# Layer norm and attention: the bf16 rows of the layer norm are placed in the memory of the attention's result tiles

### Which function is being tuned?

```python
xn = _layernorm(x, axis=-1)                 # x: (8, 2048, 1024) fp32
s = _L0_attn_ref(xn, ...)                   # gated linear recurrence over time, 4 heads
g = _silu(_L0_ffn_ref(xn, ...))             # mixture of experts: 8 routed (top 2) and 1 shared
return x + s * g

def _L0_attn_ref(x, ...):                   # cut
    shifted = jnp.pad(x, ((0, 0), (1, 0), (0, 0)))[:, :T]
    delta = shifted - x
    z = jnp.tanh((x + delta * mu_x) @ W_x1.T).reshape(B, T, 5, lr)
    mus = jnp.einsum('blnr,dnr->blnd', z, W_x2.reshape(D, 5, lr)) + x_bias
    # r, w, k, v, g: five projections of x + delta * mus[i]
    def step(S, inp):                       # scanned over T
        kv = k_t[..., :, None] * v_t[..., None, :]
        o_t = einsum('bhk,bhkv->bhv', q_t, S + u * kv)
        return exp(w_t)[..., None] * S + kv, o_t
    # group norm of o, times silu(g), then:
    return o @ W_o.T
```

### What does the change do?

The four `xb16` buffers (bf16, 128x1024) are no longer tiles of their own: they are views of the two fp32 result tiles `s_sb` of the attention, two in each. `s_sb` is now allocated first, and no tile of the attention's first steps shares its memory. The wait for the last four stores out of `xb16` is taken from VectorE's and ScalarE's way into the attention and stands in ScalarE's program ahead of the first write of `s_sb` (chunk 0). The wait that SyncE makes before it copies `xn_d` stays.

```diff
+        s_sb = [A.alloc32(D) for _ in range(2)]
+        xb16 = [View(s_sb[i // 2].h, s_sb[i // 2].off + i % 2 * D, (D,), BF16) for i in range(4)]
         xtile = [A.alloc32(D) for _ in range(4)]
-        xb16 = [A.alloc(D) for _ in range(4)]
         bst = [A.alloc32(2, 6) for _ in range(2)]
         mv = [A.alloc32(4) for _ in range(4)]
-        A.free(*xtile, *xb16, *bst, *mv)
+        A.free(*xtile, *bst, *mv)
...
-        s_sb = [A.alloc32(D) for _ in range(2)]
...
             phase_end(E, "ph_v", 1)
-            for i in range(NT - 4, NT):
-                E.wait_ge(S[f"d_xb{i % 4}"].h, S[f"d_xb{i % 4}"].at(i))
             E.wait_ge(S["d_wx"].h, S["d_wx"].at("all"))
...
             phase_end(E, "ph_a", 1)
-            for i in range(NT - 4, NT):
-                E.wait_ge(S[f"d_xb{i % 4}"].h, S[f"d_xb{i % 4}"].at(i))
             for kind, arg, b in walk(SCALAR_ORDER):
...
                     if c >= 2:
                         E.wait_ge(S[f"d_s{c % 2}"].h, S[f"d_s{c % 2}"].at(c - 2))
+                    elif c == 0:
+                        for i in range(NT - 4, NT):
+                            E.wait_ge(S[f"d_xb{i % 4}"].h, S[f"d_xb{i % 4}"].at(i))
                     E.wait_ge(S["t_s"].h, S["t_s"].at(c))
                     E.activation(s_sb[c % 2].ap(), ps[1][:, :], AF.Copy, scale=0.5)
```

### What did one profiled run look like?

One profiled execution on the slowest core, in us unless ns is written; L12 is line 12 of the kernel. 1 busy time (PEld: TensorE's weight loads), 2 busy tenths in 40 slices (PEclk: granted clock), 3 DMA queues, 4 the chain that ended last, 5 costly groups with the idle time before them and its releaser, 6 DMA issues.

```text
span 2621.0 us, 39620 instructions; the slowest of 8 cores (2591.1 to 2621.0 us)
## 1 busy us (share of the span) xinstructions
PE 2233.9 (85%) x15362; PEld 1462.3 (56%) x15362; DVE 628.2 (24%) x1084; ACT 733.8 (28%) x1507; POOL 828.6 (32%) x850
## 2 busy tenths in 40 slices
PE   2189999987999999989998989989999999999300
PEld 1155555545666666656665656657766656676100
DVE  3178888862000000000000000000000000000356
ACT  5146665543222222222111112212221112222001
POOL 1000000000310001545554545545555555553121
PEclk9989999987999999999999999999999999999655
DMA  8800370039620002989279891989559891110698
GB/s 214 142 9 17 81 137 26 17 76 173 194 81 17 33 17 52 181 143 212 44 137 170 148 159 49 166 142 218 89 106 201 138 168 49 27 25 17 191 321 273
DMA packets 152197, 305.43 MB, mean 117 GB/s; under 512 B 79606, under 2 KB 80422, under 8 KB 150160
## 3 DMA queue, kind: packets, MB, share of 16 engines
q0 software_dynamic: 117008, 187.34, 41.4%
q1 hardware_dynamic: 35008, 115.56, 14.1%
HBM read 905.54 MB, written 73.92 MB: 374 GB/s over the span
## 4 chain that ended last, share of the span: by engine, by line
PE 76%; DMA 15%; DVE 4%; issue 2%; ACT 2%; another core or an unknown queue 1%; POOL 0%; SPq 0%; DVEq 0%; ACTq 0%; POOLq 0%
PE ps L788 31%; PE ps L766 29%; DMA arena<-wall,arena 6%; DMA out<-arena 3%; PE ps L638 3%; PE ps L707 3%; PE ps L542 2%; DMA arena<-x 2%; DMA xn_d<-arena 2%; PE ps L588 1%; DMA arena<-s_scr 1%; PE ps L662 1%; PE ps L573 1%; PE ps L575 1%
## 5 line engine op out<-in xcount | busy, mean ns | idle before, releaser
L521 POOL DMA_INDIRECT arena<-wall,arena x736 | 728.0, 989 | 900.2 <-PE ps L766 483.1
L788 PE MATMUL ps<-arena 128*128 128x512 bf16 x3968 | 888.1, 384 | 41.0 <-DMA arena<-wall,arena 36.0
L766 PE MATMUL ps<-arena 128*128 128x256 bf16 x7936 | 877.6, 273 | 8.0 <-issue 6.3
L766 PEld LDWEIGHTS ps<-arena 128*128 128x128 bf16 x7936 | 776.7, 98 | 110.2 <-issue 13.2
L1332 ACT ACTIVATE arena<-ps,arena 128x256 bf16<-128x256 f32 x992 | 402.5, 475 | 1398.0 <-PE ps L766 1306.6
L788 PEld LDWEIGHTS ps<-arena 128*128 128x128 bf16 x3968 | 389.6, 99 | 517.1 <-issue 75.8
L1107 DVE COPY arena<-ps 128x512 f32<-128x512 f32 x124 | 77.0, 683 | 905.9 <-PE ps L788 848.2
L1097 DVE COPY arena<-ps 128x1024 bf16<-128x1024 bf16 x46 | 29.8, 687 | 782.5 <-PE ps L748 782.4
L447 POOL DMA_DIRECT2D arena<-wall x8 | 4.3, 552 | 556.3 <-PE ps L638 503.2
L638 PE MATMUL ps<-arena 128*128 128x512 bf16 x512 | 117.2, 379 | 1.4 <-DVE arena L871 1.1
L862 DVE TENSOR_TENSOR arena<-ps,arena 128x512 bf16<-128x512 f32 x160 | 104.5, 683 | 32.3 <-PE ps L588 30.8
(11 more groups left out here) (165 smaller groups left out, 1179.8 us busy)
## 6 DMA issues: line engine op xcount, KB each, us to landing
ys_d<-arena SPq DMA_DIRECT2D x46, 512.0 KB
arena<-x SPq DMA_DIRECT2D x32, 512.0 KB, 9.2
arena<-wall POOLq DMA_DIRECT2D x8, 2048.0 KB
arena<-xs_d SPq DMA_DIRECT2D x23, 512.0 KB
arena<-wall,arena POOLq DMA_INDIRECT x736
s_scr<-arena SPq DMA_DIRECT2D x16, 512.0 KB, 2.6
ysh_d<-arena SPq DMA_DIRECT2D x16, 512.0 KB
arena<-ysh_d SPq DMA_DIRECT2D x16, 512.0 KB, 9.6
```

The source lines that it names most:

```text
L521: E.indirect_dma_start(out=ring[q][:, a * 2048:(a + 1) * 2048], out_offset=None, in_=wrows, in_offset=rows(wrows, u32(idx_w)[:, k, q * NA ...
L766: ins = E.matmul(hbank(u)[:, f % 2 * G:f % 2 * G + G], w_[:, fi, c, :], rhs, start=(c == 0), stop=(c == NC_ - 1))
L788: ins = E.matmul(out, Hb[:, f, th * 128:(th + 1) * 128], w_[:, fi, dh * 512:(dh + 1) * 512], start=(f == 0 and kind == "D"), stop=(f == 31))
```

### How long did it take before?

| | |
|---|---|
| time, median of 3 runs | 2623.95 us (2621.27 to 2628.42) |
| the profiled execution's own time | 2622.57 us |
| its span, slowest core (core 3) | 2621.0 us |
| spans of the 8 cores | 2591.1 to 2621.0 us |
| busy: TensorE / VectorE / ScalarE / GpSimd | 85% / 24% / 28% / 32% of the span |
| chain that ended last | PE 76%, DMA 15%, VectorE 4%, issue 2%, ScalarE 2% |
| of it, DMA `xn_d<-arena` | 2% |

### Did it help?

New time over old: 0.9858, so faster.

The changed kernel takes 0.9858 of the time before, with a 95% interval of 0.9824 to 0.9892: about 37 us of 2624 are gone (28 to 46 us by the interval). Its executions took 2584.42, 2585.28 and 2592.13 us; before, 2621.27 to 2628.42 us.

A forecast was written before the change was run, and what follows sets the result against it. The prediction took the kernel to be bound by DMA where the change acts: 39.3 us gained, 2 us taken off, so 2623.95 - 37 = 2587 us, range 2576 to 2607 us.

The forecast's parts named there:

- The main cause: Start of the attention: VectorE and ScalarE wait for the last bf16 stores, on the slowest core one piece of 41.43 us.
- The size: From ScalarE's last layer norm eviction to VectorE's first attention work: 117.65 - 78.34 = 39.3 us gained, shifting all later work.
- The moved wait is free: Ahead of the first result-tile write: that write would come near 148 us, after stores landed at 117.5 us, costing nothing.
- The weights are no new limit: Attention's weight loads: output weights land near 116 us, gate weights near 104 us; all arrive before use.
- The 2 us taken off: Deducted from the 39.3 us gain for VectorE and PE now running beside a loaded DMA.
- The feared way to the other side: Engines stall on late transfers; expert stage gives the rest back through clocks or weight reads: near 2632 us; slower 0.03.

### Why was the prediction right?

**The main cause.** In the kernel before, VectorE and ScalarE stood still at the start of the attention, for 38.9 us after the last eviction of the layer norm on the mean of the 8 cores, until the last bf16 rows had left memory that the attention's first tiles reuse. The change makes those rows lie in the result tiles, which the attention writes only after its first output projection, so the engines go on at once: the attention starts at 73.9 us instead of 114.9 us on the mean of the cores, and the time falls by 1.42%. With the new memory plan kept and only the wait put back, the kernel took 1.0015 (0.9991 to 1.0039) of the time before; so it is the wait, and not the new places of the tiles.

**The size.** The prediction took 39.3 us as the gain on the slowest core, from the end of ScalarE's last eviction of the layer norm to VectorE's first work of the attention. That gap was 38.9 us on the mean of the cores before and is 0.3 us after, so the wait was worth 38.6 us. The attention's start moved by 41.0 us on the mean of the cores and by 45.2 us on that core (117.6 to 72.4 us); the rest of it is a layer norm that ended earlier in the execution traced (73.7 against 76.0 us on the mean). The time fell by 37 us, as forecast, with 28 to 46 us left by the interval.

**The moved wait is free.** Forecast: the first write of a result tile comes some 30 us after the stores are out. Measured: the stores were out by about 113 us, the first write came at 150.5 us, and it was released by the output projection. What decides is not how long a transfer takes but how late its memory is needed: the transfer still takes 42 us.

**The weights are no new limit.** Forecast: every weight lands ahead of its first use even with the use 39 us earlier. Measured on the slowest core: the value weights landed 25 us ahead of their use, those of the output projection 33 us. The least of the 8 cores was 16 and 24 us.

**The 2 us taken off were put in the wrong place.** The prediction expected VectorE and TensorE to lose about 2 us by running beside loaded DMA engines. They lost nothing that shows. From the first VectorE work of the attention to the first output projection it was 69.8 us on one core (core 3) before, in nearly idle DMA, and 69.8 us after, with the DMA engines full for the first 48 us of it; on the mean of the 8 cores it was 70.5 us before and 70.6 us after. The Trainium skill, in "SBUF — State Buffer" under "SBUF: two separate sides", says that engine ports and DMA ports of SBUF are physically separate and cannot contend; this case's trace agrees, with 69.8 us both times.

So it is in part luck that the sum came out to the microsecond. The 2 us were not lost there; the 37.2 us by which the span of the slowest core fell are the difference between two cores. The one that was last before started the attention at 117.6 us and took 2503.4 us from there; the one that is last after (another core) started at 73.6 us and took 2510.2 us: 44.0 us earlier, 6.8 us longer. On the mean of the cores that stretch changed by 0.7 us only. With the wait put back it differed from the kernel before by up to 12.2 us on a single core, so 6.8 us is within what differs between two executions. On the core that is last now, transfers of gathered expert weights hold 11% of the chain of waits, on the one before 6%; but the core that is last now had 11% before the change as well, so this share does not explain the 6.8 us, and their cause stays open.

**The feared way to the other side.** It needed a gain given back through lower clocks or colliding weight reads. The recurrence kept its length (416.3 us before, 416.5 us after from the first to the last output projection on one core), and the mean stretch to the end kept its own. In the traces shown the granted clock stayed at 0.938 to 0.945 on all cores, against 0.943 to 0.945 before.

**Why the wait was so long.** Packets by queue in the wait of the kernel before, core 3, 75 to 118 us (packets, MB, share of 16 engines):

```profile
q0 software_dynamic: 811, 6.69, 95.0%
q1 hardware_dynamic: 393, 0.70, 4.9%
```

The second of these queues held the stores, the first the weights. The stores' queue got one packet for every two of the weights' queue, but its packets moved 1.8 KB each on the mean and the others 8.2 KB, so it had 4.9% of the engines' time. Counted by size, 344 of the stores' 393 packets were rows of 2 KB, of 0.10 us at most, and 376 of the weights' 811 were pieces of 16 KB, of 1.58 us at the median: for each row of a store that left, about one such piece of a weight went through as well. The Trainium skill, in "DMA: Bandwidth & Descriptors" under "Queues, rings and completion order", says that each DMA engine takes turns between its queues packet by packet. The trace agrees in kind: the stores were served all along (32 to 65 rows started in every 5 us from 75 to 110 us), and not behind all the weights. Whether a packet that the profile counts is one such turn, no run here shows.

That the weights are the cause is shown by a run: with the old memory plan and the old wait, but the three largest weights (and the small loads queued behind them) held back until the stores were out, the wait shrank from 36.6 to 43.6 us on the 8 cores to 3.5 to 9.5 us, and the kernel took 0.9877 (0.9853 to 0.9900) of the time before, the same gain within the intervals.

**ScalarE's wait counted by itself.** With the wait put back on ScalarE alone the kernel took 0.9957 (0.9933 to 0.9982): about 70% of the gain were gone, though VectorE was free, since TensorE then waited 28.8 us for ScalarE's first tanh. VectorE's wait alone was not put back; in the kernel before, the chain of waits goes from the store to VectorE's first work.

### What carries over to other kernels?

When a chain of waits shows a small store of tens of microseconds at a stage's border, look for what is queued beside it, and for who needs its memory first. Two remedies are worth the same here, within the intervals (both at once were not tried): give the source memory to the tile that is written last, and wait there; or hold the big loads for a moment until the small store is out, where they have slack. Before moving a wait, read three times from the trace: when the transfer lands, when the new place is first written, and whether the next loads land before their now earlier use.

### What did the runs show of the hardware?

A store of 256 KB that lands in 2.1 us at best took 41.9 us beside a full queue of weight loads. In the wait of the kernel before, a row of 2 KB of the stores left for about every 16 KB piece of the weights that went through, and the stores had 4.9% of the DMA engines' time. And a stretch of VectorE, ScalarE and TensorE work took the same 69.8 us with the DMA engines full for 48 us of it as with them nearly idle (70.6 and 70.5 us on the mean of the 8 cores).
